# Two heads on two halves of TensorE's rows in both score passes of a masked attention

### What does this kernel compute?

```python
# xn = layernorm(x); per batch: target = xn [128, 256], source = ctx [128, 256]
q = einsum('oc,bct->bot', Wq, target) + bq      # 16 heads x 8
k = einsum('oc,bcs->bos', Wk, source) + bk
v = einsum('oc,bcs->bos', Wv, source) + bv
dot = einsum('bhdt,bhds->bhts', q, k) / sqrt(8)
mask = target_mask[:, :, :, None] * source_mask[:, :, None, :]
dot = mask * dot - (1.0 - mask) * 1e6
amap = softmax(dot, axis=-1) * mask
out = einsum('bhts,bhds->bhdt', amap, v)
x = x + tanh(g_xattn[0]) * out
# then: a quantised MLP, a second attention (16 heads of 16, causal), a mixture of 8 experts
```

### What does the change do?

Both passes read one head's 64 rows instead of 128 rows with zeros. In the first pass one instruction of 512 keys (two heads x 256) for half of the queries becomes two of 256 keys, one for each half of the queries, of one head; a bank of PSUM then belongs to a head and no longer to a half of the queries. In the second pass the order goes from key halves outside and heads inside to heads outside and key halves inside, and a bank belongs to a head there too. `kst` loses its plane per head, the zeroing on GpSimd and ScalarE and the waits for it, and one of the two loads.

```diff
-        kst = sb("kst", [P, NSTACK, NP, 2, F], bf16)
+        kst = sb("kst", [P, NSTACK, NP, F], bf16)
...
-                for e in range(2):
-                    r = slice(64 * e, 64 * e + 64)
-                    sp.dma_start(kst[r, z, :, e, :], rows[1, r]).then_inc(stacked(b), 16)
+                sp.dma_start(kst[:, z], rows[1]).then_inc(stacked(b), 16)
...
             for b in range(NB):
                 rstd_of(0, b, "ln_mv", b + 1, "ln_rstd")
-                if b < NSTACK:
-
-                    pool.memset(kst[0:64, b, :, 1, :].bitcast(f32), 0.0).then_inc(S["zero_lower"], 1)
                 if b == 0:
                     split(0)
...
-            act.wait_ge(S["setup_zero"], 1)
-            for z in range(NSTACK):
-                act.activation(kst[64:P, z, :, 0, :].bitcast(f32),
-                               zero[64:P, 0:1].unsqueeze(2).broadcast_to([64, NP, F // 2]), ACT.Copy)\
-                    .then_inc(S["zero_upper"], 1)
...
-                pr, tt = k // 2, k % 2
-                dve.tensor_reduce(m32[:, tt, :, pr], PS[:, k % 2, :].rearrange("p (e s) -> p e s", e=2),
+                pr, e = k // 2, k % 2
+                dve.tensor_reduce(m32[:, :, e, pr], PS[:, e, :].rearrange("p (w s) -> p w s", w=2),
                                   AX.X, ALU.max, negate=True).then_inc(S["s_max"], 1)
...
-                    if b < NSTACK:
-                        pe.wait_ge(S["zero_lower"], b + 1)
-                        pe.wait_ge(S["zero_upper"], b + 1)
...
-                pr, tt = k // 2, k % 2
-                z = b % NSTACK
-                pe.matmul(PS[:, k % 2, :], qst[:, z, pr, tt * P:(tt + 1) * P],
-                          kst[:, z, pr, :, :].rearrange("p e s -> p (e s)"), start=True, stop=True)\
-                    .then_inc(S["s_ps"], 1)
+                pr, e = k // 2, k % 2
+                z, head = b % NSTACK, slice(64 * e, 64 * e + 64)
+                for tt in range(2):
+                    mm = pe.matmul(PS[:, e, tt * F:(tt + 1) * F], qst[head, z, pr, tt * P:(tt + 1) * P],
+                                   kst[head, z, pr, :], start=True, stop=True)
+                mm.then_inc(S["s_ps"], 1)
...
-                for st in range(2):
-                    for e in range(2):
-                        mm = pe.matmul(PS[:, 2 + 2 * (u % 2) + st, e * F:(e + 1) * F],
-                                       kst[:, z, pr, e, st * P:(st + 1) * P], qst[:, z, pr, :], start=True, stop=True)
+                for e in range(2):
+                    head = slice(64 * e, 64 * e + 64)
+                    for st in range(2):
+                        mm = pe.matmul(PS[:, 2 + 2 * (u % 2) + e, st * F:(st + 1) * F],
+                                       kst[head, z, pr, st * P:(st + 1) * P], qst[head, z, pr, :],
+                                       start=True, stop=True)
                 mm.then_inc(S["t_ps"], 1)
```

More of the change, by code:

```diff
@@ L145, in gated_cross_attention_blocks @@
         attn = sb("attn", [P, F])
-        zero = sb("zero", [P, 1])
         amax = sb("amax", [P, NB, 4])
@@ L160, in gated_cross_attention_blocks @@
         y_ffn = sb("y_ffn", [P, 2, F])
-        flat_k = kst[:, :, :, :, :].rearrange("p a b c d -> p (a b c d)").bitcast(f32)
+        flat_k = kst[:, :, :, :].rearrange("p a b c -> p (a b c)").bitcast(f32)
         flat_q = qst[:, :, :, :].rearrange("p a b c -> p (a b c)").bitcast(f32)
@@ L196, in gated_cross_attention_blocks @@
         names = """ld_x ld_x2 ld_ctx ld_ctx2 ld_qk ld_v ld_mask ld_const ld_gate ld_w ld_rest
-            free_stored st_mask masks_stored setup_zero mask_ready ident_ready gate_ready tanh_ready
-            zero_lower zero_upper zero_v
+            free_stored st_mask masks_stored mask_ready ident_ready gate_ready tanh_ready
+            zero_v
             wsum_ps wtotal_ready wscale_done w1_done w2_done w1_abs ln_x ln_mv ln_rstd ln_pool
@@ L222, in stacked_count @@
         def stacked_count(b):
-            return 48 * (b // 2 + 1)
+            return 32 * (b // 2 + 1)
         FIRST = 3 * NP + 6
@@ L721, in normalise @@
                                          ALU.subtract, ALU.mult)
-            dve.memset(zero[:, :], 0.0).then_inc(S["setup_zero"], 1)
             dve.memset(ones[:, :], 1.0)
@@ L1118, in weigh_values @@
                         c0 = r * P + 32 * j
-                        p = prob[:, (2 * r + j // 2) % 4, st * 2 * F + (j % 2) * F:st * 2 * F + (j % 2 + 1) * F]
+                        p = prob[:, (2 * r + j // 2) % 4, (j % 2) * 2 * F + st * F:(j % 2) * 2 * F + (st + 1) * F]
                         mm = pe.matmul(PS[32 * j:32 * j + 32, 6, what * F:(what + 1) * F], w[:, c0:c0 + 32], p,
```

### Where does the old version spend its time?

How to read it: one execution, slowest core, us unless ns; L and a number is a source line. 1 busy time by engine, 2 the same in 40 slices (tenths; PEclk the granted TensorE clock), 3 DMA queues, 4 the chain that set the end, 5 groups by cost and what they waited for, 6 DMA issues and landing times.

```text
span 387.8 us, 6624 instructions
## 1 busy us (share of the span) xinstructions
PE 322.3 (83%) x2404; PEld 172.0 (44%) x2434; DVE 295.0 (76%) x608; ACT 199.5 (51%) x288; POOL 120.3 (31%) x180
## 2 busy tenths in 40 slices
PE   2257689999999998999658586989999788999994
PEld 1112254444445444444346353556556653444441
DVE  2738755777777879966999868788878478878886
ACT  7212255657586664676546427767674524323231
POOL 2872413151534223442337945233332000000000
PEclk9999689999999999999889989999999999999998
DMA  6478574759387000051000020000000000000000
GB/s 185 163 180 233 134 194 136 185 184 217 103 209 187 11 2 5 4 162 57 2 1 2 0 108 0 2 2 3 2 2 0 2 1 0 15 14 14 15 27 27
DMA packets 34728, 27.04 MB, mean 70 GB/s; under 512 B 2904, under 2 KB 34024, under 8 KB 34440
## 3 DMA queue, kind: packets, MB, share of 16 engines
q1 hardware_dynamic: 34696, 26.62, 24.6%
HBM read 19.14 MB, written 8.20 MB: 70 GB/s over the span
## 4 chain that ended last, share of the span: by engine, by line
PE 53%; DVE 20%; issue 7%; POOL 7%; DMA 6%; ACT 4%; SPq 1%; ACTq 0%; DVEq 0%; POOLq 0%
PE PS L1120 13%; PE PS L1303 12%; PE PS L1103 6%; PE PS L1075 5%; PE PS L1222 4%; DMA maxima<-mrows 3%; DVE m L902 3%; DVE qst L903 3%; DVE recip_z L758 2%; PE PS L1250 2%; PE PS L1346 2%; DMA qk_rows<-parts 2%; DVE amax L860 1%; POOL rstd L376 1%; DVE m L742 1%
## 5 line engine op out<-in xcount | busy, mean ns | idle before, releaser
L742 DVE TENSOR_REDUCE m<-PS 128x2 f32<-128x512 f32 x128 | 84.3, 687 | 34.8 <-PE PS L1075 32.8
L527 ACT ACTIVATE wide<-PS 128x1024 f32<-128x1024 f32 x64 | 65.4, 1023 | 39.1 <-PE PS L1103 38.4
L1075 PE MATMUL PS<-kst,qst 128*128 128x512 bf16 x108 | 46.6, 439 | 9.1 <-DMA kst<-qk_rows 5.1
L1103 PE MATMUL PS<-qst,kst 128*128 128x256 bf16 x256 | 39.0, 276 | 4.7 <-DMA qst<-maxima 3.6
L1120 PE MATMUL PS<-wide,vz 128*32 128x256 f32 x512 | 40.9, 391 | 2.3 <-DVE m L742 1.0
L689 ACT ACTIVATE hr<-hr 128x512 f32<-128x512 f32 x32 | 20.2, 630 | 40.1 <-DVE hr L968 40.1
L1120 PE MATMUL PS<-wide,oz 128*32 128x256 f32 x512 | 39.4, 379 | 0.0
L1222 PE MATMUL PS<-kst,nat 128*128 128x512 f32 x64 | 33.6, 607 | 0.6 <-issue 0.2
L1303 PE MATMUL PS<-w1f,xt 128*128 128x512 f32 x64 | 32.8, 594 | 0.0
L1303 PE MATMUL PS<-w2f,xt 128*128 128x512 f32 x64 | 32.7, 592 | 0.0
L1075 PEld LDWEIGHTS PS<-kst,qst 128*128 128x128 bf16 x128 | 12.4, 98 | 44.0 <-DVE m L742 33.8
(11 more groups left out here) (143 smaller groups left out, 568.6 us busy)
## 6 DMA issues: line engine op xcount, KB each, us to landing
qst<-qk_rows SPq DMA_DIRECT2D x8, 512.0 KB, 4.3
kst<-qk_rows SPq DMA_DIRECT2D x16, 256.0 KB, 5.7
qk_rows<-parts SPq DMA_DIRECT2D x8, 384.0 KB, 2.8
qk_rows<-parts SPq DMA_DIRECT2D x8, 256.0 KB, 3.1
qk_rows<-parts SPq DMA_DIRECT2D x8, 128.0 KB, 3.0
gate_mask<-in_mask_rows SPq DMA_DIRECT2D x1, 1024.0 KB, 8.7
w1f<-in_w_t SPq DMA_DIRECT2D x1, 1024.0 KB, 7.9
w2f<-in_w_t SPq DMA_DIRECT2D x1, 1024.0 KB, 9.7
```

The lines of the kernel that those rows point to most:

```text
L527: act.activation(prob[:, u % 4, :], PS[:, bank:bank + 2, :].rearrange("p a f -> p (a f)"), ACT.Exp, scale=SCALE0).then_inc(S["prob_ready"], 1)
L742: dve.tensor_reduce(m32[:, tt, :, pr], PS[:, k % 2, :].rearrange("p (e s) -> p e s", e=2), AX.X, ALU.max, negate=True).then_inc(S["s_max"], 1)
L1075: pe.matmul(PS[:, k % 2, :], qst[:, z, pr, tt * P:(tt + 1) * P], kst[:, z, pr, :, :].rearrange("p e s -> p (e s)"), start=True, stop=True)\
L1103: mm = pe.matmul(PS[:, 2 + 2 * (u % 2) + st, e * F:(e + 1) * F], kst[:, z, pr, e, st * P:(st + 1) * P], qst[:, z, pr, :], start=True, stop ...
```

### What were the times without the change?

| | |
|---|---|
| median of 3 runs | 390.31 us |
| the profiled execution, its span | 387.8 us |
| TensorE busy | 322.3 us (83%) |
| weight loads busy (they overlap the matmuls) | 172.0 us (44%) |
| VectorE busy | 295.0 us (76%) |
| ScalarE busy | 199.5 us (51%) |
| GpSimd busy | 120.3 us (31%) |
| granted TensorE clock, 60 to 180 us | full |
| score matmuls of the first pass, 512 columns (L1075) | 46.6 us busy |
| score matmuls of the second pass, 256 columns (L1103) | 39.0 us busy |
| row maxima on VectorE (L742) | 84.3 us busy, 34.8 us idle before them |

### What was expected?

The prediction took TensorE to bound the loop. Gains of 12 us in the loop, 1.5 us in the tail and 3 us at the start sum to 16.5 us: 390.3 - 16.5 = 374 us, range 365 to 387.

### Faster or slower?

The edit saved 3.3% of the run time.

With the change the kernel takes 376.45 us (median of 4 runs, 374.21 to 377.71), against 389.12 us before in 4 runs beside it: ratio 0.967, 95% interval 0.963 to 0.972, so 12.7 us faster. The two profiled executions differ by 15.4 us (387.8 and 372.4 us of span).

What follows compares the result with a forecast made beforehand.

Steps and rivals of the forecast that it cites:

- TensorE paces the loop: In the loop of head pairs, TensorE is busy 19.18 of 20 us and has no room; VectorE, at 15.29, has.
- Starts in order, so that three of eight slots go (0.32 us per pair): Score matmuls between two weighings overlap only where the half changes, saving three slots of 0.107 us per pair.
- 50 pairs gain 16 us, less what VectorE gives back: 12 us: Loop pairs with both passes, 50 of 64, save 16 us at most; 12 us counted after VectorE's share.
- VectorE's reciprocals give some back: In the loop, long reciprocals, with reductions that release the two banks, cut the gain from 16 to 12 us.
- The tail with the second pass alone, 1.5 us: The last 14 pairs, with the second pass alone, save one slot each, 1.5 us.
- Start, 3 us from four memsets of GpSimd: Ahead of the loop, four memsets of 0.89 us leave the chain: 3.6 us, counted as 3 for busy transfers.
- The rival, halves that stay serial and a weight load exposed per matmul, 400 us: Loads add 0.1 us for each of 128 score matmuls: loop up to 13 us longer; slower by over 1%, chance 0.08.
- The chance of 0.8 for faster: Whole kernel: chance 0.8 of being faster by over 1%, against 0.12 for within 1%.

### Why was the prediction right, and which step of it was not?

The forecast was 374 us; 376.45 us was measured. The gain forecast was 16.5 us; the medians give 12.7 us, and the two profiled executions, from which the stretches below are read, 15.4 us. The direction and the main cause hold: the gain comes above all from score matmuls of two heads running side by side on the two halves of the rows. With both passes on halves but padded keys the kernel takes 379.98 us; with the same instructions, order and banks on all 128 rows it takes 388.63 us, as before (388.33 us). The halves are all that differs between these two kernels.

- **TensorE paces the loop: right.** TensorE was busy 19.18 of 20 us in the loop before, and a pair went from 1.98 to 1.55 us once eight score matmuls took four slots.
- **Starts in order, so that three of eight slots go (0.32 us per pair): wrong.** Four go. A matmul of one half overtakes one that waits for the other half, in the loop (0.43 us less) and in the tail (0.21 us less, 1.54 to 1.33, where one slot of 0.107 was forecast).
- **50 pairs gain 16 us, less what VectorE gives back: 12 us. This term was mis-sized; the 47 steps measured gained 9.1 us, 0.8 us of it no gain of the halves.** The gain per pair was set too low and the number of pairs too high. Of 47 steps 18 gained the full 0.43 us, one more 0.43 us beside a wait of 0.80 us for a DMA that only this execution of before had, and 28 gained 0.2 us together. The step that was missing is the price of changing TensorE's tile form, 0.1 us each time. With the first pass alone on halves, at four changes per pair instead of two, a pair took 2.19 us instead of 1.98 and the kernel 399.09 us, 10.8 us slower than before. Nine of the 28 steps have a projection over all 128 rows between the two passes. It adds two changes and separates the halves, so that six slots are left instead of four; that alone comes out even. The projection's own stretch is 0.1 us longer too behind a matmul of 64 rows (with the first pass alone on halves 0.55 us to the next start instead of 0.45, with no change of form behind it; why is not shown). So the step goes from 2.42 to 2.50 us (v) or 2.84 to 2.92 us (q, k): these nine lose 0.8 us together, where 0.43 us each would have gained 3.9 us. Six carry the turning of the maxima and gain 0.22 us at best. The other 13 stand mostly beside a reciprocal or other work of VectorE and ScalarE; they were not taken apart one by one.
- **VectorE's reciprocals give some back: right in direction, not the main loss.** The step beside one went from 2.40 to 2.63 us. With seven eighths of the reciprocal left out, loop and tail lost 2.0 us in the new kernel and 3.1 us in the old one, but without the waits of single executions it is 2.9 and 2.3 us, so whether it costs the new one more stays open. Either is far from the whole loss: 47 steps at 0.43 us would be 20 us. The steps beside a reciprocal gained 4.6 us in the new kernel and 2.3 us in the old; in the new one 1.7 us of that came back, in steps where VectorE waited for GpSimd and held up a reduction.
- **The tail with the second pass alone, 1.5 us: measured 2.2 us.** Start, 3 us from four memsets of GpSimd: measured 3.4 us to the first weighing in one execution each, and 4.2 us (1.1%) as the distance from the kernel with both passes on halves and padded keys. The memsets did stand on the chain; without them GpSimd's second split starts 3.2 us earlier, and the limit passed from these splits to the first pass and its reductions. A part that the forecast did not have is the store of the maxima, 3.62 us instead of 5.27; whether the second key load that went made it faster was not tested.
- **The rival, halves that stay serial and a weight load exposed per matmul, 400 us: did not happen.** Doubling the weight loads of the first pass over 128 rows changed nothing (388.63 us). That the kernel with the first pass alone on halves took 399 us has another cause: the starts on either side of a change of form stand 0.1 us farther apart.

The chance of 0.8 for faster rested on the idea that different halves run together, which nothing in the profile of before showed for halves of the rows. The error of 2.5 us in the total is small by some luck: a slot too few per pair and too many pairs that gain work against each other, and the kernel before took 389.12 us beside the new one, 1.2 us less than the 390.31 us from which the gain was taken off.

### What carries over to other kernels?

Splitting the array by rows paid where matmuls of different halves were neighbours in the program; each change of the tile form that could be read here cost about 0.1 us. Count the borders as well as the slots: one pass alone on halves was a loss (399.09 us) or nearly nothing (386.34 us), both together gave 379.98 us, because together they form one stretch. It follows, though no run here tried it, that a projection or transpose over the whole array should stand beside another of its form, not between two tiled passes.

A memset for padding can stand on the first chain. Here four of 0.89 us each, ahead of the loop, were worth a third of the gain (4.2 of 12.7 us) together with a second load of the keys; the two were not separated.

### What did the runs show of the hardware that was not expected?

- Matmuls of the two halves start out of program order when one half is busy: in the kernel after, a matmul of the second pass starts at 123.01 us, though the program issues it behind a matmul of the first pass, on the other half, that starts at 123.12 us. The whole stretch agrees: the eight matmuls take four slots of 0.107 us, where starts in order would leave five. The Trainium skill, "TensorE: Matmul & The Clock Gate", Part 3, says that matmuls start in strict order with no reordering; this trace differs, and the measurement decides.
- Changing the tile form costs 0.1 us at the full granted clock, between 64*128 and 128*128 as between 128*128 and 128*32. It shows as a distance between starts of 0.32 us where two matmuls of 256 columns need 0.22; the timelines name nothing that was waited for. A change of data type alone has no such distance: before, a first-pass matmul in bf16 and an fp32 projection, both 128*128, start 0.22 us apart (82.43 and 82.65):

```profile
82.43 0.39 PE L1075 MATMUL PS<-kst,qst 128*128 128x512 bf16 x1
82.65 0.61 PE L1060 MATMUL PS<-wv,cs 128*128 128x128 f32 x4
83.10 0.60 PE L1103 MATMUL PS<-qst,kst 128*128 128x256 bf16 x4
```

  A kernel's step with a projection shows the distance again in the kernel after (75.95 to 76.27), and the projection's longer stretch (0.64 us to the next start, a change of form behind it included, against 0.45 above):

```profile
75.40 0.61 PE L1107 MATMUL PS<-wide,oz 128*32 128x256 f32 x8
75.95 0.39 PE L1060 MATMUL PS<-kst,qst 64*128 64x256 bf16 x2
76.27 0.71 PE L1047 MATMUL PS<-wv,cs 128*128 128x128 f32 x4
76.91 0.40 PE L1089 MATMUL PS<-qst,kst 64*128 64x256 bf16 x4
```

- A matmul over 64 rows is as long as one over 128: 279 ns in the mean after, 276 ns before, for 256 columns in the second pass.
